# Storing the output block in four pieces, and six PSUM banks for the shortest score rows, in an attention-plus-RWKV layer

### What is the reference?

```python
xn  = layernorm(x)                                   # x: 16 x 2048 x 1024, f32
# attention, 16 heads of 64
K, Q, V = split(xn @ W_kqv.T)
Q, K = rope(Q), rope(K)
p   = softmax(causal(Q @ K.T / 8))
att = (p @ V) @ W_o.T
# channel mixing
xr  = mu_r * xn + (1 - mu_r) * shift(xn)             # shift: the token before, zero at t = 0
xk  = mu_k * xn + (1 - mu_k) * shift(xn)
ffn = sigmoid(xr @ W_r) * (relu(xk @ W_k) ** 2 @ W_v)
y   = x + att + ffn
```

### What was edited?

Scores of at most 512 keys (nchunks == 1, which is block J = 0 of each sequence) rotate through six banks instead of four. The store of outb is issued in four pieces of 2 of the 8 channel groups (1024 of 4096 columns), each behind the second add of its weight group, in place of one store behind the eighth add. The name that the store reads is still "outb", and its semaphore still "dy".

```diff
                     if nchunks < 4:
                         if nchunks == 1:
-                            base = s % 4
+                            base = s % 6
                         elif nchunks == 2:
                             base = 2 * (s % 3)
...
                                 out=outb3[:, fco, :], in0=bank(bk), in1=xrk3[:, fco, :],
                                 op=OP.add),
                               reads=[bkey, "xrk"], writes=["outb"])
-                    A("G", lambda e, seq=seq, J=J: e.dma_start(
-                        out=y_h[seq, J], in_=outb[:]),
-                      reads=["outb"], dma_sem="dy")
+                        if fc2 == 1:
+                            k = g - 12
+                            A("G", lambda e, seq=seq, J=J, k=k: e.dma_start(
+                                out=y_h[seq, J][:, 1024 * k: 1024 * k + 1024],
+                                in_=outb[:][:, 1024 * k: 1024 * k + 1024]),
+                              reads=["outb"], dma_sem="dy")
                 return wo_emit
```

### What does the profiler show before the change?

How to read it: one execution, slowest core, us unless ns; L and a number is a source line. 1 busy time by engine, 2 the same in 40 slices (tenths; PEclk the granted TensorE clock), 3 DMA queues, 4 the chain that set the end, 5 groups by cost and what they waited for, 6 DMA issues and landing times.

```text
span 3320.8 us, 33071 instructions; the slowest of 8 cores (3280.9 to 3320.8 us)
## 1 busy us (share of the span) xinstructions
PE 2282.5 (69%) x8232; PEld 783.2 (24%) x8232; DVE 1201.4 (36%) x2365; ACT 1381.8 (42%) x2793; POOL 101.6 (3%) x125
## 2 busy tenths in 40 slices
PE   0036757667778687887787666676767778698787
PEld 0012213112222222221222222221232222322222
DVE  3035455334442234321225445532452233521122
ACT  0001430555146561567670332155406655066774
POOL 1100001000000000000000000000010000000000
PEclk9988758876778778766878866886788678856687
DMA  5964106210330003301003311411061100510000
GB/s 88 208 145 103 58 0 146 64 39 1 102 89 26 33 1 108 83 20 39 1 1 114 96 39 64 113 37 36 9 157 45 39 1 20 133 36 10 27 1 26
DMA packets 87774, 195.35 MB, mean 59 GB/s; under 512 B 6040, under 2 KB 51240, under 8 KB 85544
## 3 DMA queue, kind: packets, MB, share of 16 engines
q1 hardware_dynamic: 38480, 136.46, 12.4%
q0 software_dynamic: 49120, 56.77, 10.7%
HBM read 167.91 MB, written 31.59 MB: 60 GB/s over the span
## 4 chain that ended last, share of the span: by engine, by line
PE 49%; DVE 19%; DMA 11%; ACT 10%; issue 9%; POOL 1%; DVEq 0%; ACTq 0%; POOLq 0%; SPq 0%
PE ps L478 12%; PE ps L687 10%; PE ps L700 8%; PE ps L568 5%; PE ps L760 4%; ACT attn L579 3%; DMA qtil<-call 3%; DMA ktil<-call 3%; PE ps L611 3%; PE ps L592 2%; ACT p L710 2%; DVE call L397 2%; DVE srowt L737 2%; PE ps L379 2%; DVE xrk L513 1%
## 5 line engine op out<-in xcount | busy, mean ns | idle before, releaser
L710 ACT ACTIVATE p<-ps 128x512 bf16<-128x512 f32 (+3 forms) x1280 | 588.8, 533 | 467.5 <-PE ps L700 465.7
L579 ACT ACTIVATE attn<-ps 128x128 bf16<-128x128 f32 (+11 forms) x384 | 331.8, 864 | 849.8 <-DVE ps L574 470.2
L687 PE MATMUL ps<-p,vtok 128*65 128x512 bf16 (+3 forms) x1280 | 484.1, 415 | 104.6 <-DVE p L717 49.0
L700 PE MATMUL ps<-qtil,ktil 65*128 65x512 bf16 (+3 forms) x1280 | 422.5, 428 | 47.6 <-DMA qtil<-augh 47.6
L478 PE MATMUL ps<-xrk,wbuf 128*128 128x512 bf16 x1024 | 327.9, 450 | 119.0 <-DVE xrk L461 53.8
L379 PE MATMUL ps<-xn,wbuf 128*128 128x512 bf16 x1024 | 261.4, 404 | 142.5 <-DVE qtil L405 120.6
L717 DVE TENSOR_TENSOR p<-p,tri 128x128 bf16<-128x128 bf16 x512 | 108.9, 225 | 574.9 <-ACT p L710 568.6
L568 PE MATMUL ps<-ktil,qtil 64*128 64x512 bf16 (+3 forms) x768 | 238.3, 403 | 88.4 <-ACT attn L579 56.6
L687 PEld LDWEIGHTS ps<-p,vtok 128*65 128x65 bf16 x1280 | 161.7, 127 | 414.2 <-issue 386.7
L603 ACT ACTIVATE attn<-ps 128x640 bf16<-128x640 f32 (+3 forms) x128 | 110.6, 864 | 283.4 <-PE ps L611 233.9
L574 DVE TENSOR_TENSOR ps<-ps,maskadd 128x128 f32<-128x128 f32 x384 | 108.3, 295 | 231.5 <-PE ps L568 230.0
(11 more groups left out here) (96 smaller groups left out, 1835.8 us busy)
## 6 DMA issues: line engine op xcount, KB each, us to landing
wbuf<-wtmp SPq DMA_DIRECT2D x224, 512.0 KB, 3.9
y<-outb POOLq DMA_DIRECT2D x8, 2048.0 KB, 7.0
wtmp<-wbuf SPq DMA_DIRECT2D x28, 512.0 KB, 8.0
ktil<-call POOLq DMA_DIRECT2D x32, 256.0 KB, 9.6
qtil<-call POOLq DMA_DIRECT2D x32, 256.0 KB, 9.3
outb<-x POOLq DMA_DIRECT2D x7, 1024.0 KB, 18.7
wbuf<-wkqvt POOLq DMA_DIRECT2D x12, 512.0 KB, 17.4
rsigt<-ropemaps SPq DMA_DIRECT2D x8, 512.0 KB, 3.9
```

Source lines behind the costliest of these rows:

```text
L579: A("S", lambda e, kext=kext, h=h, qtl=qtl, base=base: e.activation(attn[:][:, 0:kext], ps[:, 512 * base: 512 * base + kext], AF.Exp, scal ...
L687: A("T", lambda e, h=h, kti=kti, qs=qs, pb=pb, j=j, nkt=nkt: e.matmul(ps[0:65, 512 * (2 + j) + qs: 512 * (2 + j) + 512], vt_ap[:, 65 * H * ...
L700: A("T", lambda e, h=h, kti=kti, qs=qs, sbk=sbk: e.matmul(ps[:, 512 * sbk + qs: 512 * sbk + 512], kt_ap[0:65, T * h + 128 * kti: T * h + 1 ...
L710: A("S", lambda e, kti=kti, qs=qs, sbk=sbk, pb=pb: e.activation(p2[pb][:, qs:512], ps[:, 512 * sbk + qs: 512 * sbk + 512], AF.Exp, scale=0 ...
```

### How fast was the old version?

| | before |
|---|---|
| time, median of 2 runs | 3334.02 us (3322.3 to 3345.74) |
| profiled execution: its own time | 3322.44 us |
| its span on the slowest core | 3320.8 us |
| spans of the 8 cores | 3280.9 to 3320.8 us |
| PE (TensorE) busy | 2282.5 us, 69% |
| DVE (VectorE) busy | 1201.4 us, 36% |
| ACT (ScalarE) busy | 1381.8 us, 42% |
| chain that ended last | PE 49%, DVE 19%, DMA 11%, ACT 10%, issue 9% |
| granted clock of 500 to 520 us (a projection stage) | 0.89 |
| granted clock of 290 to 330 us and 330 to 390 us (scores of the first block) | 0.79, 0.84 |

### What did the forecast say?

VectorE and its waits were taken to set the pace at the hand-over between blocks. Hand-overs 48 us, plus 5 at the end, minus 5 for the banks, gave 3334 + 48 = 3382 us; predicted 3380 us, range 3340 to 3430 us.

### Did it help?

Slower: a run takes 1.1% more time than it did.

The changed kernel takes 3365.53 us (median of 11 runs), the kernel before, timed again beside it, 3322.26 us (median of 10). The ratio is 1.0111, with a 95% interval of 1.0083 to 1.0139: slower by about 37 us. The two medians stand 43 us apart and the two means (3365.2 and 3328.2 us) 37 us, because three of the ten times of the kernel before lie between 3335 and 3352 us; the interval covers 28 to 46 us. The forecast was 3380 us, 1.4% above the 3334 us it started from, so its direction and mechanism held.

A forecast was written before the change was run, and what follows sets the result against it.

The forecast's parts named there:

- the seven hand-overs: From one block's output projection to the next K projection: adds wait for stored pieces, about 6.9 us each, 48 us in all.
- the end: After the last block: 7.9 us of late adds, partly paid by a final piece landing 3 us sooner; 5 us more.
- the banks: One-chunk scores: a third bank pair removes at most 4.9 us of TensorE's waits for ScalarE, in two blocks; 5 us counted.
- The two terms of loss: Late adds at the seven hand-overs, 48 us, and after the last block, 5 us.
- the 1.0 us gap: Before the first K drain of a hand-over: the only slack that can win back part of the 7.9 us delay.
- The turn: Output adds: issue 0.57 us, landing 4 us, wake-up 0.1 us, two adds of 0.7 us; 6.1 us, three per hand-over.
- The estimate of the landing: Store of outb: a piece lands in 4 us, estimated from 7.0 us for the whole store and 3.9 us for a 512 KB load.
- The 0.1 us: Output adds: wake-up time from a piece's landing to the add waiting for it, 0.1 us.
- The forecast's way to the other side: At the hand-over: pieces landing in about 2 us hide under two fills of 3.5 us, nothing waits; about 3322 us.

### Why was the prediction right, and where its sizes were off?

**The main cause.** The loss of about 37 us (ratio 1.0111) is the wait of the output adds, in which VectorE adds each filled bank of the output projection into the output tile, for the pieces of that tile stored before them. The program tracks the output tile under one name, so the third, fifth and seventh add of each block must wait until the previous piece has landed, though it read other columns. With the same 32 stores but a name for each quarter of the tile, the kernel took 3321.1 us, ratio 0.9984 (0.9958 to 1.0011): the loss was gone. With the four-piece store alone, without the six score banks, it was 1.0136 (1.0114 to 1.0159). That makes the needless wait the cause, and neither the size of the stores nor their number, which costs 1.5 us once, at the end.

**The sum.** The forecast was 48 us for the seven hand-overs, from a block's first output add to the first drain of the next K projection (VectorE empties a bank), 5 us more at the end, and 5 us less for the banks. In the traces it was 41 us, 2.5 us and at most 1 us. The two terms of loss were 9.5 us too long, and 5 us of that were taken back by a gain that didn't come: that part is luck. The level of 3380 us, 14.5 us above the measured 3365.5 us, owes most of its distance to its start: 3334 us, the median of two runs, lay 12 us above the 3322.26 us of the later ten.

**Where it acts.** The prediction held that the K drains behind the adds run without a gap and so can't win the delay back, but for the 1.0 us gap before the first of them. That held: over the seven hand-overs the last add came 6.9 us later than before (20.7 us behind the first add in place of 13.8), and the first K drain 5.9 us later (21.35 in place of 15.5); the gap of 0.98 us was gone, and the K projections that follow stayed at 242.8 us in all (242.4 before).

**The turn.** A turn, from one pair of adds to the next, was put at 6.1 us: 0.57 us to the issue, 4 us to land, 0.1 us, two adds. The estimate of the landing was the term that was too long: a 512 KB piece took 3.6 us in the median of the slowest core, and the three pieces of a hand-over that an add waits for 3.65, 3.15 and 3.5 us (means of 8 cores). The 0.1 us was too short: from the landing to the add it was 0.23 us. From the second add to the third, the fifth and the seventh the adds' starts stand 5.2, 5.4 and 6.0 us apart, 16.6 us in place of the 17.6 us that the forecast's terms give. So the last add was 6.9 us late and not 7.9, and the loss per hand-over was 5.9 us and not 6.9, 41 us and not 48 for seven. With pieces of 256 KB, seven waits and a landing of 2.3 us the turn (of one add) fell to 3.8 us and the kernel took 3441.5 us in its one run, so the turn's make-up is borne out at a second size. The forecast's way to the other side, no wait at all if a piece landed in 2 us, fails by its own terms: 0.57 + 2 + 0.1 + 1.4 = 4.1 us is longer than the two fills of 3.5 us.

The landings measured at 256 KB, 512 KB, 1 MB and 2 MB of f32 output are 2.3, 3.6, 4.9 and 7.0 us, and of the last piece, when no other transfer is under way, 2.3, 2.9, 4.1 and 6.6 us. The Trainium skill, "DMA: Bandwidth & Descriptors", section "Anatomy of one DMA — SWDGE (gpsimd) path", gives a fixed part of about 2.0 us plus the bytes at 436 GB/s; an estimate worked out from it is 2.6, 3.2, 4.4 and 6.8 us. The runs agree within 0.5 us at each size; the measured times decide.

**The end.** After the last block 5 us of loss were forecast, 7.9 us of late adds less 3 us for a final piece that lands sooner, and 2.5 us measured (24.6 to 27.1 us). The last store was issued 4.8 us later than before, landed in 2.9 us in place of 6.6, and GpSimd's closing DRAIN, an instruction at the end of the program, took 1.5 us more, which the forecast had not counted: 4.8 - 3.7 + 1.5 = 2.6 us. The DRAIN is the same on every core, 2.03 us with 8 stores, 2.44 with 16, 3.50 with 32 (with one name or with four) and 4.40 with 64. Before and after (ns min/median/max, first and last start us):

```profile
L790 POOLq DRAIN  x1: 2028/2028/2028, 3318.6 to 3318.6; - x1
```

```profile
L793 POOLq DRAIN  x1: 3498/3498/3498, 3362.9 to 3362.9; - x1
```

The same terms give the 1.6 us that the early store gained alone, without the waits: each piece waits for the one before it, so the last one was issued 0.6 us later than the whole store was (0.2 to 1.1 us by core), it landed 3.7 us sooner, and the DRAIN took back 1.5 us.

**The banks.** 5 us of gain were counted for six score banks in place of four. The wait of TensorE for ScalarE did fall, from 4.9 to 1.0 us in the first block, but its wait for VectorE rose from 1.2 to 3.2 us, and that stage became shorter by only 0.8 us, the same stage of the second sequence by 0.1 us, of some 104 and 103 us. The term should have been 1 us at most. With the banks alone the ratio was 1.0036 (1.0000 to 1.0071), which leaves open whether they cost a few us.

**What was left out.** TensorE's clock. Where a wait leaves both of its banks full, it stands idle and may come back at 1.2 GHz. In the changed kernel the fifth fill of a bank in an output projection ran at over 300 ns from one matmul to the next in more than half of the cases (216 ns before); there the next landing hides most of it. With two pieces of 1 MB it does not: in the first hand-over TensorE stood idle for 3.7 us and its granted clock was 0.97 before the wait and 0.55 behind it; the next fill ran at a median of 420 ns, and one wait cost 1.7% (1.0143 to 1.0198) where I had expected 0.3 to 0.6%. The Trainium skill, "TensorE: Matmul & The Clock Gate", section "HAM oscillation — how this bites in real kernels", tells of this pattern for a load, a wait for data between bursts that makes the next burst start cold. The trace agrees, by 0.97 and 0.55; here the wait is for a store, by way of the adds that must empty the banks.

### What carries over to other kernels?

Splitting a store only overlaps it if the dependency tracking is split too: when pieces share a name, the next write waits for a landing that it has nothing to do with, and the split turns one free store into a chain of store latencies. Before cutting a transfer, ask who writes that tile next and what the tracker will make it wait for, and price a wait at the landing of a piece less the work it hides; the landing falls far less than in proportion to the size (7.0 us for 2 MB, 2.3 us for 256 KB). Here the most that the finer store gave, with names of its own, was 1.6 us.

### What did the runs show that I had not expected?

- Fewer waits need not cost less. One wait in each hand-over (two pieces, 5.45 us in the first, 3376.8 us in all) was at least as dear as three of some 4 us (four pieces, 3365.5 us). The one landing was longer (4.9 us against 3.6), and TensorE resumed at 1.2 GHz behind it with nothing left to hide that, which by an estimate from the rows was 2 of the 6.3 us. With eight pieces TensorE waited more often but more briefly for a bank (37 waits of 1.7 us in the mean on the slowest core, against 8 of 4.6 us with two pieces), and most fills stayed at 216 ns a matmul: at most 23% of the third to eighth fills ran at over 300 ns.
- The profile put 7 of the changed kernel's 24 waits of an add for a store (30.8 us of 134.3 us of waits on these adds) down to matmuls of the K projection, which the adds don't depend on, and 3 more to matmuls of the output projection. The issue time of the store and its landing show the true releaser.
- The number of stores has a small price of its own where nothing hides it: GpSimd's closing DRAIN grew from 2.03 us with 8 stores to 4.40 us with 64.
